# Splitting a value group around the first scores of the next pair of heads

**Profiler page.** How to read it: one execution, slowest core, us unless ns; L and a number is a source line. 1 busy time by engine, 2 the same in 40 slices (tenths; PEclk the granted TensorE clock), 3 DMA queues, 4 the chain that set the end, 5 groups by cost and what they waited for, 6 DMA issues and landing times.

```text
span 523.7 us, 15268 instructions
## 1 busy us (share of the span) xinstructions
PE 497.5 (95%) x5678; PEld 390.4 (75%) x5678; DVE 407.7 (78%) x725; ACT 384.2 (73%) x730; POOL 332.8 (64%) x295
## 2 busy tenths in 40 slices
PE   4988899999999999999999999999999999889997
PEld 3547568876887688868886888688868888756796
DVE  6994988778877887788778877887788657768774
ACT  3678767887788778877887789778877898327511
POOL 8687746884678567956785678567955799500000
PEclk9999999999999999999999999999999999999999
DMA  8867941415131513240324132413331320000000
GB/s 239 208 144 203 269 108 25 100 44 120 30 91 45 120 24 90 53 115 18 91 64 105 27 83 71 97 28 82 80 89 34 76 58 3 2 1 1 1 2 20
DMA packets 25194, 40.08 MB, mean 77 GB/s; under 512 B 4528, under 2 KB 9392, under 8 KB 25136
## 3 DMA queue, kind: packets, MB, share of 16 engines
q1 hardware_dynamic: 25136, 39.23, 30.3%
HBM read 13.79 MB, written 0.26 MB: 27 GB/s over the span
## 4 chain that ended last, share of the span: by engine, by line
PE 76%; DVE 16%; issue 4%; ACT 3%; DMA 1%; POOL 0%; ACTq 0%; DVEq 0%
PE bank L1092 12%; PE bank L1077 12%; PE bank L1106 9%; PE bank L1147 9%; PE bank L1163 9%; PE bank L1148 8%; PE bank L1173 5%; DVE max_part L723 4%; PE bank L1379 3%; DVE kv_hi L672 3%; DVE v L763 2%; PE bank L1387 1%; PE bank L1324 1%; PE bank L1057 1%; PE bank L1193 1%
## 5 line engine op out<-in xcount | busy, mean ns | idle before, releaser
L492 POOL TENSOR_TENSOR probs_lo<-probs,probs_hi 128x512 f16<-128x512 f32 x248 | 291.9, 1192 | 113.3 <-ACT probs_hi L546 109.5
L541 ACT ACTIVATE probs<-bank 128x512 f32<-128x512 f32 x256 | 154.7, 604 | 52.0 <-PE bank L1148 40.5
L723 DVE TENSOR_REDUCE max_part<-bank 128x1 f32<-128x512 f32 x256 | 165.8, 684 | 17.9 <-PE bank L1106 17.9
L546 ACT ACTIVATE probs_hi<-bank 128x512 f16<-128x512 f32 x248 | 149.4, 602 | 0.0
L1147 PE MATMUL bank<-q_both,k_st 128*128 128x256 f16 x512 | 125.8, 273 | 5.1 <-DVE q_both L783 3.2
L1148 PE MATMUL bank<-q_both,k_st 128*128 128x256 f16 x512 | 125.6, 272 | 0.0
L1163 PE MATMUL bank<-v,probs_hi 128*128 128x129 f16 x1024 | 99.3, 220 | 2.0 <-DVE probs_hi L868 2.0
L1106 PE MATMUL bank<-k_hi,q_pad 128*128 128x512 f16 x256 | 93.9, 378 | 2.5 <-DVE max_part L723 2.2
L1163 PEld LDWEIGHTS bank<-v,probs_hi 128*128 128x128 f16 x1024 | 76.6, 98 | 25.1 <-DVE probs_hi L868 3.0
L1173 PE MATMUL bank<-v,probs_lo 128*128 128x65 f16 x1024 | 71.1, 193 | 0.6 <-POOL probs_lo L492 0.4
L1148 PEld LDWEIGHTS bank<-q_both,k_st 128*128 128x128 f16 x512 | 49.9, 98 | 16.2
(11 more groups left out here) (183 smaller groups left out, 769.8 us busy)
## 6 DMA issues: line engine op xcount, KB each, us to landing
k_st<-k_hi SPq DMA_DIRECT2D x128, 128.0 KB, 2.3
k_st<-k_lo SPq DMA_DIRECT2D x64, 128.0 KB, 2.3
kv_raw<-in_w_kv SPq DMA_DIRECT2D x9, 256.0 KB, 2.7
w_sb<-in_w SPq DMA_DIRECT2D x1, 1280.0 KB, 13.2
q_raw<-in_w_q SPq DMA_DIRECT2D x9, 128.0 KB, 2.5
probs<-in_ctx_main SPq DMA_DIRECT2D x2, 512.0 KB, 5.9
probs<-in_ctx_tail SPq DMA_DIRECT2D x4, 256.0 KB, 6.6
v<-in_ctx_main SPq DMA_DIRECT2D x2, 512.0 KB, 10.0
```

The source lines that it names most:

```text
L492: pool.tensor_tensor(probs_lo[:, t % PROBS, :], probs[:, t % PROBS, :], probs_hi[:, t % PROBS, :], ALU.subtract).then_inc(lo_ready, 1)
L541: act.activation(probs[:, t % PROBS, :], score_b[t % 2][:, :], ACT.Exp).then_inc(probs_ready, 1)
L546: act.activation(probs_hi[:, t % PROBS, :], score_b[t % 2][:, :], ACT.Exp).then_inc(hi_ready, 1)
L723: dve.tensor_reduce(max_part[:, j % 4, j // 4:j // 4 + 1], banks[j % len(banks)][:, :], AX_X, ALU.max).then_inc(max_taken, 1)
```

**Timings so far.**

- time, median of 3 runs: 524.55 us (524.55 to 525.2)
- the profiled execution: time, span: 525.43 us, 523.7 us
- busy share: PE, DVE, ACT, POOL: 95%, 78%, 73%, 64%
- granted TensorE clock: 1.0 of full speed
- PE's share of the chain that ended last: 76%
- scores of one tile on PE, issued one after another (4 products): 0.44 us
- weighing of one tile, rounded part, then rest (4 products each): 0.23 us, 0.12 us
- one value group on PE (20 products): 1.12 us
- two ACT instructions that follow each other without a pause: begin 0.48 to 0.5 us apart, 0.6 us each

**Computes.**

```python
def _L0_xattn_ref(x, context, Wq, Wk, Wv, Wo, bo):
    ...
    q = heads(x @ Wq)
    k = heads(context @ Wk)
    v = heads(context @ Wv)
    scores = jnp.einsum('bhid,bhjd->bhij', q, k) * scale
    attn = jax.nn.softmax(scores, axis=-1)
    out = jnp.einsum('bhij,bhjd->bhid', attn, v)
    out = out.transpose(0, 2, 1, 3).reshape(x.shape[0], x.shape[1], INNER)
    return out @ Wo + bo
...
x = x + _L0_xattn_ref(_layernorm(x, axis=-1), ctx_768, ...)
x = x + _L0_attn_ref(_layernorm(x, axis=-1), ...)
x = x + _L0_ffn_ref(_layernorm(x, axis=-1), ...)
```

**Change tried.**

`values` gets a first and an end tile, and reports the group as made only with its last tile. At each seam, TensorE's order was: scores of tile 0 of the next pair, weighings of tiles 30 (rounded) and 28 (rest), the whole seventh value group. It becomes: the two weighings, the first two tiles of the seventh value group, scores of tile 0, the other two tiles. The diff without the calls in the first pair's preparation, where only the way in which `former` is passed differs:

```diff
@@ -1078,7 +1078,7 @@
                                     start=(s == 0), stop=(s == 4))
                 ins.then_inc(kv_ready, 1)
 
-            def values(n, g, former=True):
+            def values(n, g, first=0, end=GROUP, former=True):
                 if g == 0:
                     pe.wait_ge(wv_split, n * 2 + 2)
                 if not former:
@@ -1087,11 +1087,12 @@
                     pe.wait_ge(k_lo_ready, n * CHUNKS + CHUNKS - 1 + g)
                 else:
                     wait_values(g - 1, n)
-                for j in range(GROUP):
+                for j in range(first, end):
                     for s, (w, at, data) in enumerate(five(2 * P, 3 * P)):
                         ins = pe.matmul(kv_b[g % 2][:, j * P:(j + 1) * P], data[:, tokens(P * (GROUP * g + j), P)],
                                         w[:, at:at + P], start=(s == 0), stop=(s == 4))
-                ins.then_inc(kv_ready, 1)
+                if end == GROUP:
+                    ins.then_inc(kv_ready, 1)
 
             def max_scores(n, j, former=True):
 
...
@@ -1239,10 +1240,11 @@
                 for t in range(HEAD, TILES):
                     scores(p, odd, t)
                     prepare(p + 1, t, lambda: weigh(p, t))
-                scores(p + 1, 1 - odd, 0)
                 weigh_hi(p, TILES - 2)
                 weigh_lo(p, TILES - 4)
-                values(p + 1, GROUPS - 2)
+                values(p + 1, GROUPS - 2, 0, GROUP // 2)
+                scores(p + 1, 1 - odd, 0)
+                values(p + 1, GROUPS - 2, GROUP // 2, GROUP)
                 for t in range(1, HEAD):
                     scores(p + 1, 1 - odd, t)
                     if t == 1:
```

More of the change, by code:

```diff
@@ L1212, in _ @@
             first_maxima(CHUNKS - 3)
-            values(0, 0, False)
-            values(0, 1, False)
+            values(0, 0, former=False)
+            values(0, 1, former=False)
             first_maxima(CHUNKS - 2)
-            values(0, 2, False)
-            values(0, 3, False)
+            values(0, 2, former=False)
+            values(0, 3, former=False)
             first_maxima(CHUNKS - 1)
-            values(0, 4, False)
-            values(0, 5, False)
+            values(0, 4, former=False)
+            values(0, 5, former=False)
             max_rows(0)
@@ L1224, in _ @@
                 if t == 1:
-                    values(0, GROUPS - 2, False)
+                    values(0, GROUPS - 2, former=False)
                 if t == 3:
-                    values(0, GROUPS - 1, False)
+                    values(0, GROUPS - 1, former=False)
                 if t >= HI_LAG:
```

**After the run.** The edit cost 1.4% of the run time.

The changed kernel takes 532.82 us (median of 6 runs, 532.15 to 535.51), the kernel before 524.95 us beside it (6 runs): a ratio of 1.0135, 95% interval 1.0113 to 1.0157. It is slower by 1.35% by this ratio, and by 1.5% by the medians.

The account below looks back on a forecast made before the run. The prediction took TensorE to set the pace at the seam, with ScalarE close behind. From 524.55 us it took off 1.0 us for six seams and added 0.45 us at the last: 524.0 us, 522.4 to 524.9 in 8 of 10 cases.

Parts of the forecast that it names:

- TensorE's wait for VectorE's row of maxima: At six of seven seams, before the next pair's first scores: 0.53 us each, 3.2 us in all, filled by ready work.
- ScalarE has the slack for a later first exponential: At these seams, the first exponential comes about 0.38 us later at no cost; ScalarE's value copy already idled 0.30 us.
- The sixth scores still wait for ScalarE: At six seams, TensorE arrives up to 0.5 us early and waits; about 0.17 us each is kept, 1.0 us in all.
- 0.45 us lost at the last seam: At the last seam, first scores are delayed about 0.9 us; less ScalarE's 0.35 us slack, 0.45 us was charged.
- The rival for slower: At the seams, ScalarE has no slack at the copy: 3.1 us lost, 527.6 us; slower by over 0.2% given 0.08.

**Why the prediction was wrong.**

The forecast was 524.0 us, between 522.4 and 524.9 us; the kernel took 532.82 us. The main cause: where two pairs of heads meet (the seven seams), VectorE's second product of the former pair's output is now issued 0.07 us behind a GpSimd subtraction, where it was 0.05 us in front of it before, and it takes 1.24 us in place of 0.28. TensorE's transposes of that output wait 0.86 us for it, seven times, 6.0 us in all. With the two products joined into one, and TensorE's new order kept, the kernel took 525.2 us in place of 532.82 us. There the transposes begin 0.45 us after the sixth scores, and in the changed kernel 1.47 us: 1.02 us at each seam, 7.1 us in all. (The idle time in the trace is less than that, since a matmul's row overlaps the next one.)

- *TensorE's wait for VectorE's row of maxima, in front of a pair's first scores, goes: 3.2 us.* Right. It is not in the trace any more; at one seam the next pair's first scores begin at 316.19, 0.58 us after the row is there (315.61).
- *ScalarE has the slack for a later first exponential.* Right. Its copy of the next value group begins 0.97 us after the first exponential (317.87 and 316.90), where it was 1.39 us before (at another seam, 366.92 and 365.53), so the delay is absorbed.
- *The sixth scores still wait for ScalarE, and only about 0.17 us of 0.53 us is left.* The mechanism is right: they wait 0.36 us for the fourth tile's rounded exponential. Counted from where TensorE has finished the last weighing before the next pair's first scores (311.22 before, 315.06 after), this exponential ends 6.98 us later before (318.20) and 6.85 us later after (321.91): 0.13 us gained. It begins 0.24 us earlier (317.61 and 321.21), but lasts 0.70 us in place of 0.59. With the products joined, from seam to seam it is 52.63 us in place of 52.73: 0.10 us gained, on a forecast of 0.17 us.
- *0.45 us lost at the last seam.* Right in size: with the products joined, the time from the last row copy to the end is 108.0 us (523.2 - 415.2) in place of 107.6 us. So by the traces the reordering alone gains 6 x 0.10 - 0.4 = 0.2 us, on a forecast of 0.55 us.
- *The step that failed: of the tasks behind the scores, the prediction followed only ScalarE.* The sum 524.55 - 1.0 + 0.45 = 524.0 us has no term for VectorE's chain to the transposes (copy, reciprocal, sum, two products), though it ended only 0.11 us ahead of them before (318.59 and 318.70). Neither did it ask which GpSimd instruction the earlier ScalarE would release. By the traces that 0.13 us was itself the trigger: GpSimd's subtraction for the fourth tile waits for this exponential, so it began at 7.14 us behind the point above before (318.36) and begins at 7.00 us after (322.06), while the second product is issued at 7.09 us (318.31) and at 7.07 us (322.13). The product hardly moved, since it follows the first one, which is held by the subtraction before; and that one ends 7.01 us behind the point in both kernels (318.23 and 322.07). Two events that were 0.05 us apart changed places.
- *The rival for slower was 527.6 us, if ScalarE had no slack.* The direction came true, by another way and at more than twice the size.

That the order at VectorE and GpSimd decides is shown from both sides: when GpSimd's subtraction was made to wait for the two products in the changed kernel, they took 1.33 us in place of 2.28 us and the kernel 527.36 us, which is not told apart from the kernel before (ratio 0.9993 to 1.0049); and in the kernel before, with no change on TensorE, making the products in three instructions took it to 532.64 us, beside 525.73 us, with a wait of 0.81 us for the third. That it was ScalarE's gain of 0.13 us which turned the order is read from the two traces; no run moved it alone.

**What to carry to other kernels.**

A small VectorE instruction that reads two operands from SBUF (the on-chip memory) can cost the rest of a GpSimd instruction beside it, here 1.24 us in place of 0.28. Where such instructions lie on a path with little slack, they should be few and joined: here the time went by how many of them were issued behind a running GpSimd instruction, and little by their size. Before a reordering is costed, follow each engine whose work is released earlier or later by it to the next point where two engines meet, and look for pairs of instructions that are less than the shift apart; a gain of 0.1 us may flip one of them and cost 1 us. A gap that disappears from the trace shows that its cause is gone, and nothing of what the path does next.

**What the runs showed of the hardware.**

A product of VectorE with two operands in SBUF (128x128, f32) takes 0.28 us by itself and 1.12 to 1.24 us when a GpSimd subtraction of 1.16 us (128x512, f32 and f16 to f16) has begun before it. It does not get slower in proportion, it is held until the other has ended: the 128x64 product, issued 0.09 us behind a subtraction, took 1.17 us and ended 0.08 us after it; the 128x128 one ended 0.15 us after it, and the 128x256 one, of 1.26 us, 0.28 us after it. By themselves the three take 0.21, 0.28 and 0.43 us at the shortest, so some 0.13 to 0.15 us of each passes while it is held. The trace shows this as a longer instruction and not as idle time of VectorE. The other way round GpSimd is held as well: the subtraction that came 0.05 us behind a product took 1.25 us in place of 1.16. VectorE's instructions with one operand in SBUF and the other in a TensorE bank do not show it: the value subtraction (128x512) took 0.68 to 0.69 us each of the 58 times in both kernels, beside a running GpSimd or not. An instruction that goes from SBUF to SBUF with one operand (L672, 128x256) took from 0.29 to 1.97 us in the kernel before; what the long ones lay beside was not followed.

The Trainium skill, page "SBUF — State Buffer", section "SBUF: two separate sides", says that a VectorE instruction with two SBUF inputs and a GpSimd instruction that reads SBUF share a port pair as an "exclusive lock", "not a bandwidth split", and that whichever starts first gets it for the whole instruction. The rows above agree, 1.24 us against 0.28 us by an order that differs by 0.12 us.

ScalarE's instructions without a pause begin 0.48 us apart, but in a stretch without a pause they come to last longer one by one: of the stretch that began at 316.90 with 0.60 us, the tenth, the rounded exponential at 321.21, lasted 0.70 us. In such a stretch the results come a little later than the spacing of the starts tells.
